# Gate rows copied out of PSUM first, and exponents' evictions ahead of a SiLU on ScalarE, in an AdaLN block with gated delta-rule attention

## What was changed

The gate's bank is read by one copy only and is then given back; the sign, the limit and the products follow in a step of their own (`gate_limit`), one slot on, with four operations on the copied row instead of the former ones on the bank. The additional `yield` puts each later step of `late_mods` one slot on as well. In the slots of convolved tiles in which the inverse's lane begins at a multiple of four units or one unit below it, the lane's steps are put ahead of `put_out()`, and so ahead of the SiLU of the tile before and of its store; the lane's place before the taps is the same as before.

```diff
@@ late_mods
             if r % 2:
                 step("mod_gate", r=r, n=r // 2 - 1, bank=4 + 2 * p, free=free)
-                pfree(p, ("v_gn", 5 * (r // 2 - 1) + 3))
+                pfree(p, ("v_gn", 5 * (r // 2 - 1) + 1))
+                yield
+                step("gate_limit", n=r // 2 - 1)
@@ the loop over tiles
                 tick("a_conv")
+                pairs_due = running[0] and slot > 4 and made["kk"] < 16
+                if pairs_due and made["kk"] % 4 in (0, 3):
+                    side(0)
                 put_out()
                 if merging:
                     side(0, 1)
-                if running[0] and slot > 4 and made["kk"] < 16:
+                if pairs_due:
                     side(0)
                 for k in range(3):
                     step("conv_tap", j=3 + tile, bank=i, y=y, tap=tap, d=k)
@@ vector, mod_gate
-                ts(sgn[:, :], src, 0.0, 2.0, ALU.is_ge, ALU.mult).then_inc(sem("v_gn"), 1)
+                row = gnat[:, n, :]
+                e.tensor_copy(row, src).then_inc(sem("v_gn"), 1)
+            elif kind == "gate_limit":
+                n = st["n"]
+                k = 5 * n
+                row = gnat[:, n, :]
                 e.wait_ge(sem("v_gn"), k + 1)
-                ts(sgn[:, :], sgn[:, :], -1.0, None, ALU.add, None).then_inc(sem("v_gn"), 1)
+                ts(sgn[:, :], row, 0.0, 2.0, ALU.is_ge, ALU.mult).then_inc(sem("v_gn"), 1)
                 e.wait_ge(sem("v_gn"), k + 2)
-                tt(gnat[:, n, :], src, sgn[:, :], ALU.mult).then_inc(sem("v_gn"), 1)
+                e.scalar_tensor_tensor(row, sgn[:, :], -1.0, row, ALU.add, ALU.mult).then_inc(sem("v_gn"), 1)
                 e.wait_ge(sem("v_gn"), k + 3)
-                ts(gnat[:, n, :], gnat[:, n, :], 0.25, None, ALU.max, None).then_inc(sem("v_gn"), 1)
+                ts(row, row, 0.25, None, ALU.max, None).then_inc(sem("v_gn"), 1)
                 e.wait_ge(sem("v_gn"), k + 4)
-                tt(gnat[:, n, :], gnat[:, n, :], sgn[:, :], ALU.mult).then_inc(sem("v_gn"), 1)
+                e.scalar_tensor_tensor(row, sgn[:, :], -1.0, row, ALU.add, ALU.mult).then_inc(sem("v_gn"), 1)
```

## What the kernel has to compute

```python
mod = (silu(c) @ wmod).reshape(4, 6, 1, 512)       # shift, scale, gate: twice
sa, ca, ga, sb, cb, gb = (mod[:, i] for i in range(6))
ga = (2 * (ga >= 0) - 1) * maximum(abs(ga), 0.25)  # gb likewise
h = layernorm(x) * (1 + ca) + sa                   # x: 4 x 512 x 512, float32
q, k, v = silu(conv4(h @ Wq)), silu(conv4(h @ Wk)), silu(conv4(h @ Wv))
beta, g = sigmoid(h @ Wb), -exp(A_log) * softplus(h @ Wa + dt_bias)
o = gated_delta_rule(l2norm(q) / 8, l2norm(k), v, g, beta)   # 6 heads, state 64 x 128
o = rmsnorm(o) * norm_weight * silu(h @ Wg)
x = x + ga * (o @ Wo)
h = layernorm(x) * (1 + cb) + sb
out = x + gb * ((silu(h @ w_gate.T) * (h @ w_up.T)) @ w_down.T)
```

## The kernel as it stood

| | |
|---|---|
| median of 3 runs | 1077.62 us (1077.3 to 1078.75) |
| profiled execution | 1076.69 us, its span 1074.6 us |
| busy: PE, DVE, ACT, POOL | 1041.7 (97%), 631.3 (59%), 374.8 (35%), 211.1 us (20%) |
| mean granted clock of TensorE | 0.993 |
| stretch 100 to 130 us: PE, DVE, ACT busy | 28.10, 10.03, 15.22 us |
| stretch 130 to 160 us: PE, DVE, ACT busy | 27.91, 16.24, 23.09 us |
| stretch 200 to 275 us: PE, DVE, ACT busy | 74.47, 70.64, 38.62 us |

### One profiled run, no edit

The page is one execution under the profiler, slowest core; times in us unless marked ns, Lnnn a source line. Parts: engine busy times, 40 slices in busy tenths (PEclk is TensorE's granted clock), DMA queues, the critical chain, the costliest instruction groups (busy, mean ns, idle before and its releaser), DMA issues.

```text
span 1074.6 us, 18630 instructions
## 1 busy us (share of the span) xinstructions
PE 1041.7 (97%) x7356; PEld 841.1 (78%) x7356; DVE 631.3 (59%) x994; ACT 374.8 (35%) x685; POOL 211.1 (20%) x164
## 2 busy tenths in 40 slices
PE   7999999999999999999899999999999999999998
PEld 4776667877677888888677887888888888888886
DVE  6977357999956777787864324343342433334366
ACT  3676574445545333333463112121112212122110
POOL 1312300021035555444411000000000000004191
PEclk8999999999999999999999999999999999999999
DMA  6505235839266566675620001010000101001223
GB/s 223 186 10 157 42 83 162 255 99 219 59 176 128 134 133 134 163 171 123 220 70 30 1 1 59 1 59 1 30 30 1 59 1 34 25 1 69 79 79 118
DMA packets 153430, 97.34 MB, mean 91 GB/s; under 512 B 93568, under 2 KB 130688, under 8 KB 153216
## 3 DMA queue, kind: packets, MB, share of 16 engines
q1 hardware_dynamic: 153344, 96.16, 32.9%
HBM read 64.67 MB, written 31.46 MB: 89 GB/s over the span
## 4 chain that ended last, share of the span: by engine, by line
PE 83%; DVE 8%; issue 3%; ACT 2%; DMA 2%; SPq 1%; POOL 0%; DVEq 0%; ACTq 0%
PE ps L1293 79%; PE ps L1301 3%; DVE t L1901 2%; ACT t L1630 2%; DVE t L2006 2%; DVE t L1906 1%; SPq L1170 1%; PE ps L1513 1%; DVE t L1911 1%; DVE t L2103 1%; DMA t<-scrA 1%; DVE t L1994 1%; DVE t L2114 0%; DMA t<-scrU 0%; DMA t<-in_wmod 0%
## 5 line engine op out<-in xcount | busy, mean ns | idle before, releaser
L1293 PE MATMUL ps<-t,t 128*128 128x512 f32 (+6 forms) x6488 | 989.0, 336 | 21.9 <-DVE t L1901 6.4
L1293 PEld LDWEIGHTS ps<-t,t 128*128 128x128 f32 (+4 forms) x6488 | 783.1, 165 | 206.2 <-issue 39.6
L1901 DVE TENSOR_TENSOR t<-ps,t 128x512 f32<-128x512 f32 (+4 forms) x306 | 208.2, 701 | 257.0 <-PE ps L1293 242.6
L1630 ACT ACTIVATE t<-t 128x512 fp32r<-128x512 f32 (+10 forms) x339 | 189.0, 579 | 306.8 <-DVE t L1901 201.6
L1901 DVE TENSOR_TENSOR t<-t,t 128x512 fp32r<-128x512 f32 (+15 forms) x212 | 167.2, 794 | 109.3 <-ACT t L1630 100.8
L1630 ACT ACTIVATE t<-ps 128x512 f32<-128x512 f32 (+5 forms) x202 | 109.1, 552 | 312.9 <-PE ps L1293 296.5
L2387 POOL TENSOR_TENSOR t<-t,t 128x512 f32<-128x512 f32 x16 | 22.3, 1392 | 375.3 <-DVE t L1901 373.1
L2006 DVE SCALAR_TENSOR_TENSOR t<-ps,t,t 128x511 f32<-128x511 f32 (+2 forms) x108 | 80.2, 747 | 2.9
L1630 ACT ACTIVATE t<-ps,t 128x512 f32<-128x512 f32 (+2 forms) x93 | 54.5, 618 | 24.5 <-PE ps L1301 10.6
L1301 PE MATMUL ps<-t,t 128*128 128x128 f32 (+1 forms) x388 | 55.9, 278 | 4.2 <-DVE t L1906 2.3
L1301 PEld LDWEIGHTS ps<-t,t 128*128 128x128 f32 (+1 forms) x388 | 43.5, 142 | 14.9 <-issue 6.5
(11 more groups left out here) (50 smaller groups left out, 237.3 us busy)
## 6 DMA issues: line engine op xcount, KB each, us to landing
scrU<-t SPq DMA_DIRECT2D x60, 256.0 KB, 3.2
t<-in_wf SPq DMA_DIRECT2D x16, 768.0 KB, 4.2
t<-scrU SPq DMA_DIRECT2D x32, 288.0 KB, 4.9
t<-scrU SPq DMA_DIRECT2D x32, 192.0 KB, 3.5
t<-in_W SPq DMA_DIRECT2D x19, 256.0 KB, 2.9
t<-in_x SPq DMA_DIRECT2D x16, 256.0 KB, 3.8
t<-in_wmod SPq DMA_DIRECT2D x4, 1024.0 KB, 6.5
t<-in_x SPq DMA_DIRECT2D x32, 128.0 KB, 2.8
```

Of the source, the lines that this page charges most:

```text
L1293: return e.matmul(o, l, r_, start=start, stop=stop, skip_group_check=True)
L1630: return e.activation(o, i, f, **kw)
L1901: return e.tensor_tensor(o, a, b, op)
```

## Expected

TensorE was taken to bound the 28 us where the change acts, waiting only for taken banks; 1.4 us from the gates plus 1.4 us from the exponents made 2.8 us less, 1074.8 us, between 1073.5 and 1077.3 us.

## Measured

The edit hardly moved the run time (-0.26%).

Timed side by side, the kernel takes 1074.78 us with the change (20 runs, 1073.42 to 1079.78) and 1078.95 us without (20 runs, 1075.29 to 1082.17). The ratio is 0.9974, 95% interval 0.9963 to 0.9984: some 2.8 us less, between 1.7 and 4.0 us. The means lie 3.4 us apart. The ratios leave out four executions, between 1480 and 5194 us, that lay far above all others of the same kernels.

What follows compares the result with a forecast made beforehand.

Steps and rivals of the forecast that it cites:

- freeing the second gate's bank early: Second gate on VectorE: copy plus shift by one projection cut waits of 1.43 + 0.31 us to about 0.31, 1.4 us gone.
- its time for the bank: Second gate's bank, given back at 124.35 us after the third VectorE step, would be free at about 123.2 us with a copy.
- The exponents' term: ScalarE's table load ahead of the SiLU: first two evictions end some 1.4 us sooner, 0.7 of TensorE's 2.09 us wait remain.
- TensorE would keep the gain to the end: After the changed stretch TensorE, busy almost without a gap, should keep the 2.8 us to the end: 1074.8 us.
- The rival: Delayed SiLU and store hold up the next tile's first pass and taps, banks release late: 1079.5 us; slower given 0.07.

## Afterwards

### Why the forecast of 2.8 us less came true, and why two of its steps did not

The forecast was 1074.8 us, 2.8 us below the 1077.62 us known for the kernel before. The 2.8 us were the sum of two waits of TensorE thought of as independent: 1.4 us by freeing the second gate's bank early and moving it one projection on, and 1.4 us by evicting the exponents ahead of a SiLU. The time measured was 1074.78 us, the ratio 0.9974 (0.9963 to 0.9984), some 2.8 us less. The total holds; how it comes about was different, so that the size came out right by luck. That the time agrees to 0.02 us is luck twice over: the kernel before, timed in 20 runs beside it, has a median of 1078.95 us, 1.3 us more than the forecast started from.

**The main cause is the one slot by which the `yield` moves the last modulation row and the second gate.** The `yield` alone, with the gate's old arithmetic and the SiLU in its old place, gave a ratio of 0.9972 (0.9957 to 0.9987), and in its trace neither the wait of 1.43 us behind the gate's arithmetic nor the wait of 2.09 us behind the exponents' evictions is left. From the sixteen small transposes of TensorE to its last products of keys, a stretch with the same work in it in every kernel ("mark to mark"), it took 85.18 us, against 88.00 us before and 84.96 us with the whole change.

**The copy out of the bank was credited with what the shift does.** The forecast named both and did not ask which; its time for the bank, free some 1.1 us earlier with a copy, was right, but it did not ask what the next bank waits for. With the copy and its new arithmetic in the old slot, the ratio was 1.0006 (0.9993 to 1.0019): the wait of 1.43 us for the gate's pair fell to 0.26 us, and 1.10 us came back at the next pair, of which some 0.5 us (an estimate) came from one gate step that took 1.20 us in this trace instead of 0.68 us. VectorE evicts the keys' products, which hold that pair, behind the gate's other steps. The wait behind the exponents' evictions stayed at 2.24 us. A bank freed early won nothing that the timed runs resolve, as the same engine was still busy ahead of the next bank's eviction. The Trainium skill, PSUM — Partial Sum Buffer, section Engine vs sequencer instructions, states that VectorE's and ScalarE's queues are strict FIFO; the trace agrees: the eviction begins at 126.56 us, as the gate's last step ends (125.43 us, 1.20 us).

**The exponents' term had the right size, but it could not be added.** With the lane put ahead of the SiLU and nothing else changed, it did what was forecast: TensorE's wait behind the evictions fell from 2.09 to 0.64 us, and the stretch between the marks by 1.39 us; the ratio, 0.9991 (0.9972 to 1.001), does not resolve that. But the gates' part (the copy, the new arithmetic and the `yield`, with the SiLU in its old place) already brings the stretch to 84.96 us, the same as the whole change, and no wait behind the evictions is left in its trace. Its ratio, 0.9968 (0.9951 to 0.9986), leaves nothing to be seen for the exponents' part. So the step that failed is the sum: after the gates' part, 2.09 us were taken to be still there. With the whole change the evictions come so early that ScalarE waits for TensorE instead; its timeline after the change:

```profile
140.89 0.49 ACT L1635 ACTIVATE t<-ps 128x384 f32<-128x384 f32 x1 [0.26 <-PE ps L1298]
```

**Why moving a gate removes a wait behind ScalarE.** The exponents come in groups of four units. Between the second and the third group runs a chain beside TensorE. In the timeline of all engines of the kernel before:

```profile
132.37 1.01 DVE L2072 SCALAR_TENSOR_TENSOR t<-ps,t 128x384 f32<-128x384 f32 x2
...
132.95 4.92 SPq L1170 DMA_DIRECT2D scrA<-t  x8
...
139.14 0.56 DVE L2072 SCALAR_TENSOR_TENSOR t<-ps,t 128x384 f32<-128x384 f32 x1 [1.38 <-DMA scrA<-t]
139.62 2.31 DVE L2006 SCALAR_TENSOR_TENSOR t<-ps,t,t 128x511 f32<-128x511 f32 x3
...
143.96 1.64 ACT L1630 ACTIVATE t<-ps 128x384 f32<-128x384 f32 x4
...
144.88 0.58 PE L1293 MATMUL ps<-t 64*64 64x64 f32 x24 [2.09 <-ACT t L1630]
```

VectorE evicts two units of products (132.37 us), SyncE issues eight stores (132.95 us, 4.92 us), VectorE waits for a store before it may write the buffer again (139.14 us), then come the taps, and behind them on ScalarE the SiLU, the table load and the evictions (143.96 us). TensorE, through with its work at 142.79 us, waits 2.09 us for that chain. Where it does other work before it gets there, the wait shrinks by that much. The gate's matmul, moved into this stretch, takes 0.95 us and waits 0.33 us itself, which is 1.28 us. The remaining 0.8 us come from a shorter chain, in two parts. From the start of the second group's matmuls to VectorE's eviction of the two units it was 7.96 us before (124.41 to 132.37) and 7.49 us with the gates' part alone (123.38 to 130.87), since ScalarE's table load and the evictions no longer stand behind the gate's steps. From there to the first eviction of the third group it was 11.59 and 11.27 us, with the eight store issues in 4.92 and 4.60 us.

That the gate's place counts was tried: with the gates' part and the second gate four slots later still, so that its matmul stands behind the fourth exponents and its arithmetic later too, the wait came back with 2.02 us, the stretch grew from 84.96 to 86.74 us, and the ratio was 0.9997 (0.9976 to 1.0017). Its chain kept the first saving (7.47 us) and more than lost the second (12.02 us instead of 11.27), with the store issues in 5.35 us. The 1.28 us no longer filled and the 0.75 us of the longer chain make 2.03 us, next to the 2.02 us measured. Whether those issues were slow by chance or because of what ran beside them stays open. So it is shown that the wait depends on the gate's place; the split into 1.28 and 0.8 us is an account read from the traces.

**What the forecast left out.** The `yield` also moves the last but one modulation row. In every trace with the `yield`, TensorE's first exponents waited 0.50 us; in the kernel before and with the exponents' part alone they waited 0.16 us. The gate's own matmul waited 0.33 us for its pair. These 0.34 and 0.33 us, 0.67 us in all, were not in the sum. By chance they took back just what the sum had left standing too much, 2.09 us behind the exponents instead of 1.4 us: 1.43 and 2.09 us of waits went and 0.67 us came, which makes 2.85 us. Between the marks 3.04 us were measured, and some 2.8 us in the timed runs. The forecast also said that TensorE would keep the gain to the end. Behind the marks it waited 0.93 us at 181.69 us in the kernel before, and 1.02 and 1.55 us at the same place in the two traces of the whole change, so up to 0.6 us of the gain went there.

**The rival did not come about.** It held that the delayed SiLU would release banks late in several slots and that the kernel would take 1079.5 us, 1.9 us more. With only the lane put ahead of the SiLU no new wait of TensorE of that kind appeared by 300 us, and the ratio's interval ends at 1.001, 1.1 us more. The table load stands at 1.28 us in every trace, and after it ScalarE went on at once (in the kernel before 142.66 us, 1.28 us, next evictions at 143.96 us). The Trainium skill, ScalarE: Activation LUTs, section What ACT_TABLE_LOAD costs, gives 1283 ns for the load, with which the trace agrees, and a drain of 1380 ns more, which does not show in these rows: the SiLU ahead of it had ended at 142.64 us.

### What to carry to other kernels

Two waits of one engine, one soon after the other, need not be two savings. Ask what the engine was waiting for in the second, how long that chain runs beside it, and how much of other work the engine has before it gets there; a small piece of work moved into the gap can be worth as much as a faster chain. A bank that is freed earlier helps little when the engine that frees it is also the one that the next bank is waiting for. And when a change does several things at once, run each alone: here one line, the `yield`, carried it.

### What the runs showed of the hardware

The granted clock fell for short stretches in every traced execution, and for the one program with two traces at different places. With the whole change its mean between 275 and 290 us was 0.77 in one trace, so part of that stretch ran at the lower of its two levels (1.2 GHz), and 1.00 in the other (2.4 GHz throughout), with merges of 32-column matmuls and TensorE busy for 13.81 and 13.84 of the 15 us; before both, it had been at 1.00. The same 330 matmuls took 19.18 us in the one and 16.47 us in the other. In the eight traces of this case the mean clock of that stretch was 1.00 four times and 0.77 to 0.89 four times. The 2.7 us between the two are as much as the whole change wins, so a single profiled span cannot judge a change of this size; marks with the same work between them can, where the granted clock between them is the same.
